# Expert tiles of a mixture-of-experts layer: x preparation of a later tile moved behind the rows for the second product

## The edit

Three moves, all inside the loop over expert tiles. ScalarE makes the x high part of tile i+4 after the sum of squares of tile i, where it made it ahead of that. VectorE makes the x low part of tile i+4 after the low part of h of tile i, at the end of the tile, where it made it right after the product h. SyncE issues the transpose of h of tile i first, then that of x of tile i+4. No instruction is added or removed.

```diff
@@ SyncE
                 for b in range(LAST if last else U):
                     i = j * U + b
+                    turn_h(i, b)
                     if i + X_AHEAD < TILES:
                         turn_x(i + X_AHEAD, b)
-                    turn_h(i, b)
                     if not (static and i < AHEAD):
                         store_y(i - AHEAD)
@@ ScalarE
                     gate_out(i, b, first=static and i < 2)
+                    h_square(i, b)
                     if i + X_AHEAD < TILES:
                         x_high_e(i + X_AHEAD)
-                    h_square(i, b)
                     if i >= AHEAD:
                         y_rows(i - AHEAD)
@@ VectorE
                 V.scalar_tensor_tensor(h, ps_gu[b][:, M:2 * M], inv_gu[:, bass.ds(i, 1)], g, ALU.mult, ALU.mult
                                        ).then_inc(eh_ok, 1)
-                if i + X_AHEAD < TILES:
-                    x_low_e(i + X_AHEAD, b)
-
                 c = slice(b, b + 1)
                 dve.wait_ge(hsq_ok, i + 1)
@@
                 V.scalar_tensor_tensor(hrow[:, b % 2, 1, :], h, h_scale[:, c], hrow[:, b % 2, 0, :], ALU.mult, ALU.subtract
                                        ).then_inc(ehlo_ok, 1)
+                if i + X_AHEAD < TILES:
+                    x_low_e(i + X_AHEAD, b)
```

## The computation

```python
gp = leaky(einsum('th,ehm->etm', x, w_gate))
up = einsum('th,ehm->etm', x, w_up)
y_all = einsum('etm,emh->eth', gp * up, w_down)
y_sel = y_all[topk_idx, arange(T)[:, None], :]
y = (y_sel * topk_w[..., None]).sum(1)
p = leaky(x @ sw_gate) * (x @ sw_up) @ sw_down
return x + y + p
```

## Baseline

| what | value |
|---|---|
| time, median of 3 runs | 591.35 us (591.05 to 592.6) |
| profiled execution, its own time | 587.91 us |
| its span | 586.1 us |
| TensorE busy | 568.5 us (97%) |
| VectorE busy | 412.4 us (70%) |
| ScalarE busy | 309.3 us (53%) |
| GpSimd busy | 172.5 us (29%) |
| DMA, mean | 249 GB/s |

### Profiler output for the unedited kernel

One profiled execution on the slowest core, in us unless ns is written; L12 is line 12 of the kernel. 1 busy time (PEld: TensorE's weight loads), 2 busy tenths in 40 slices (PEclk: granted clock), 3 DMA queues, 4 the chain that ended last, 5 costly groups with the idle time before them and its releaser, 6 DMA issues.

```text
span 586.1 us, 9625 instructions
## 1 busy us (share of the span) xinstructions
PE 568.5 (97%) x2594; PEld 280.3 (48%) x2594; DVE 412.4 (70%) x911; ACT 309.3 (53%) x595; POOL 172.5 (29%) x247
## 2 busy tenths in 40 slices
PE   5899999999999999999999999999999999999997
PEld 1224746556473444444434444444444465655646
DVE  2588788777887676667566666666664278797976
ACT  2667858243535676677676666666655221122220
POOL 0000000000344233323233322333200388776850
PEclk9999999999999999999999999999999999999999
DMA  8999949835638999999999999999993677989792
GB/s 284 401 385 377 334 144 323 286 109 181 229 83 186 245 264 252 262 260 263 228 251 247 259 210 232 247 233 261 237 203 100 231 235 232 369 314 349 239 328 82
DMA packets 176545, 145.86 MB, mean 249 GB/s; under 512 B 119728, under 2 KB 136112, under 8 KB 176496
## 3 DMA queue, kind: packets, MB, share of 16 engines
q1 hardware_dynamic: 165696, 109.85, 70.1%
q0 software_dynamic: 10800, 35.40, 20.3%
HBM read 89.24 MB, written 28.05 MB: 200 GB/s over the span
## 4 chain that ended last, share of the span: by engine, by line
PE 49%; DMA 14%; DVE 13%; SPq 9%; POOL 6%; ACT 5%; issue 4%; DVEq 0%; POOLq 0%; ACTq 0%
PE bank L1248 16%; PE bank L1182 14%; PE bank L1264 9%; PE bank L1197 6%; POOL wexp L575 5%; DMA htx<-in_xT 3%; SPq L448 3%; SPq L441 3%; PE bank L1161 2%; DMA wexp<-in_xT 2%; DVE wexp L806 2%; DMA htx<-in_w_up 2%; DMA htx<-gs_t 2%; DMA area<-in_w_up 1%; DVE gs_t L976 1%
## 5 line engine op out<-in xcount | busy, mean ns | idle before, releaser
L1264 PE MATMUL bank<-wexp,htx 128*128 x426 | 103.3, 379 | 2.9 <-issue 1.8
L1248 PE MATMUL bank<-wexp,xb 128*128 x432 | 99.0, 379 | 0.7 <-issue 0.7
L1248 PE MATMUL bank<-wexp,area 128*128 x420 | 96.4, 379 | 0.0
L1182 PE MATMUL bank<-xb,swgu 128*128 128x512 f16 x384 | 83.7, 379 | 0.4 <-DVE xb L853 0.4
L536 POOL COPY idx_e<-slot_tok 128x1 int32<-128x1 int32 x71 | 14.8, 209 | 235.1 <-DVE xb L988 119.4
L1182 PE MATMUL bank<-htx,swgu 128*128 128x512 f16 x384 | 83.7, 379 | 0.0
L540 POOL DMA_INDIRECT area<-in_x,idx_e x71 | 72.4, 1019 | 13.9 <-POOL idx_e L536 10.8
L575 POOL DMA_INDIRECT wexp<-slot_rows,idx_c x64 | 70.6, 1104 | 18.4 <-issue 11.6
L1264 PEld LDWEIGHTS bank<-wexp,htx 128*128 128x128 f16 x426 | 41.0, 98 | 55.1 <-issue 7.1
L1248 PEld LDWEIGHTS bank<-wexp,xb 128*128 128x128 f16 x432 | 41.7, 98 | 53.1 <-issue 4.0
L1248 PEld LDWEIGHTS bank<-wexp,area 128*128 128x128 f16 x420 | 40.8, 98 | 50.0 <-issue 1.5
(11 more groups left out here) (157 smaller groups left out, 687.4 us busy)
## 6 DMA issues: line engine op xcount, KB each, us to landing
slot_rows<-area SPq DMA_DIRECT2D x71, 256.0 KB, 3.6
htx<-in_xT SPq DMA_DIRECT2D x5, 1024.0 KB, 10.2
wexp<-in_w_gate SPq DMA_DIRECT2D x9, 512.0 KB, 8.8
wexp<-in_w_up SPq DMA_DIRECT2D x9, 512.0 KB, 9.6
area<-in_w_down SPq DMA_DIRECT2D x9, 512.0 KB, 5.8
wexp<-in_xT SPq DMA_DIRECT2D x4, 1024.0 KB, 13.9
acc<-in_xT SPq DMA_DIRECT2D x4, 1024.0 KB, 9.2
acc<-in_x SPq DMA_DIRECT2D x4, 1024.0 KB, 5.8
```

Source lines behind the costliest of these rows:

```text
L1182: last = mm(ps[b][:, :], swgu[:, which, wp, k, m * P:(m + 1) * P], xhl[:, xp, k, :], start=n == 0, stop=n == 3 * KH - 1)
L1248: last = mm(ps_gu[b][:, :], xts[b][:, xp * KH + k, :], w, start=n == 0, stop=n == 3 * KH - 1)
L1264: last = mm(ps_y[b][:, :], hts[:, b, hp * KM + m, :], w, start=n == 0, stop=n == 3 * KM - 1)
```

## Timing with the edit

The edit cost 4.7% of the run time.

| | before | after |
|---|---|---|
| time, median of four runs | 591.62 us (591.05 to 592.6) | 619.58 us (618.34 to 620.55) |
| ratio | | 1.047, 95% interval 1.0443 to 1.0496 |
| profiled execution, its span | 586.1 us | 618.7 us |
| expert stage, first to last leaky (L1055) | 273.75 us | 302.78 us |

The change makes the kernel slower by 28 us. All of that lies in the expert stage, which grew by 29.0 us from the first of its 71 leakys to the last (176.49 to 450.24 us before, 180.83 to 483.61 after). The profiled execution of before was also some 4 us short ahead of this stage, so the spans differ by more than the medians do.

A forecast was written before the change was run, and what follows sets the result against it. TensorE's 3.89 us a tile bounds the kernel before; after, the ScalarE-VectorE series of about 4.23 us does. Plus 23 us for the loop and 6 for splits, less about 4 and 3, was put at about +24: 615 us, range 602 to 629.

The forecast's parts named there:

- The loop: Expert stage, ScalarE and VectorE in series: 4.49 us a tile by durations, about 4.23 with overlaps, above TensorE's 3.89.
- Tiles with an extra split: Ten expert tiles: an added VectorE instruction like the x low part, some 0.65 us each, 6 us.
- Late pieces: Expert stage: VectorE's waits for late pieces, 8.5 us in all, may no longer be hidden.
- the longer loop: Expert stage: the loop exceeds TensorE's 3.89 us by about 0.34 us for each of 67 tiles, 23 us.
- the last four tiles: End of the expert stage: these tiles have no x work and win back about 4 us.
- pauses that TensorE already had: Expert stage: 3 us of pauses TensorE has already, taken off the added time.

## Review

### Why the prediction was right, and which of its terms were off

The forecast was 615 us (602 to 629), 24 us more than before, and 619.58 us were measured. The main cause, shown by runs: ScalarE and VectorE work on one tile in turn, each waiting for the other, and the move on ScalarE put the x high part into this series, ahead of the copy of the down product and the high part of h, and the x low part closes the same series on VectorE. One turn of it, from the leaky of one tile to that of the next, takes 4.23 us, TensorE needs 3.89 us a tile, so TensorE starves in a stage that it had filled. With ScalarE's order put back in the changed kernel (x high part ahead of the sum of squares) the turn is 3.61 us and the time 600.62 us instead of 619.58; with all three moves kept and only the copy of the down product taken out of the series the turn is 3.65 us and the time 598.85 us; with ScalarE's move alone, in the kernel before, the turn is 4.18 us and the time 616.25 us. The x parts had been nearly free before, since they ran in gaps of the series: it turned in 2.95 us when nothing held it, x work included.

- **The loop.** The prediction added the x high part, the low part of h and the x low part to the 2.56 us from leaky to the low part of h, and took off overlaps: 4.23 us. Measured: 4.23 us in 53 of the 70 intervals. That VectorE takes its instructions in order is what the trace shows: it stands idle for 1.05 us ahead of the low part of h, while the x low part behind it already has its data. The Trainium skill states in the table at the head of its page "TensorE: Matmul & The Clock Gate" that ScalarE and VectorE have strict first-in first-out queues; for VectorE the trace agrees, as that 1.05 us in each tile shows.
- **Tiles with an extra split.** In ten tiles the two engines also split a piece of later operands. Forecast were 0.65 us more in each; measured 4.90 against 4.23, 0.67 us.
- **Late pieces.** The prediction said that VectorE's waits for late pieces, the parts of later operands that are loaded during the first 34 tiles (8.5 us in one line), may no longer be hidden. They went away: ScalarE, which had waited 7.9 us in all for the last four loads, waits 0.3 us. The loads are now issued 13.4 us apart in the mean, 11.9 before, which gives each more time.
- **What was taken off and what was left out.** This was the mis-sized term. For the longer loop the forecast had 23 us and for the splits 6, and 7 us were to come off: 4 for the last four tiles and 3 for pauses that TensorE already had. As written these terms add up to 22 us, not 24. Measured in the stage, the longer loop gave 21.6 us over 63 intervals and the splits 6.7. The last tiles gave back 2.8 us (three intervals at 2.95), two tiles at the start 0.5, and the 70 intervals of before were 1.7 us longer than TensorE's 3.886 each. Against that stood 3.4 us of one long pause and 2.2 us of the first interval (6.06 us; 5.73 before, so most of this is in the 1.7 too), neither of which had been counted. So 29 us came in the stage and 28 in the medians. The 2 us between 22 and 24 stand in no term; that they brought the forecast nearer was luck.
- **The long pause.** At 367 us TensorE stood for 3.09 us until an x transpose landed, and then its 12 matmuls took 5.30 us instead of 2.75: the granted clock from 367.30 to 372.40 us was 0.50, the 1.2 GHz level, after a stretch at 0.95 (360 to 367 us) in which it was busy for 4.21 of 7 us. ScalarE then waited 3.68 us for its bank. The Trainium skill says in "What's actually happening" on its page "TensorE: Matmul & The Clock Gate" that a clock gate follows how busy the engine has been recently; the trace agrees, since from 374 to 400 us, without pauses, the granted clock was 1.00.
- **Silent in the prediction: SyncE.** Its sum put nothing down for SyncE's swap and gave no reason, and by its reasoning VectorE's move alone would have been harmless too, as the series is then 3.62 us. The first holds inside the changed kernel only: with the x transpose issued first again there the kernel took 623.18 us, so it was luck that the silence cost nothing. In the kernel before, SyncE's swap alone costs 1.4% (599.24 us). In its profiled execution the stage was 15.5 us longer; VectorE's waits for late pieces grew from 17.1 to 25.4 us there, about half of that, and ScalarE once waited 4.2 us for an x row buffer to be transposed. That the h transpose in front holds back the loads queued behind it fits this, and was not tested by itself. VectorE's move alone took 616.02 us, through another loop: with x still first on SyncE, the h transpose waits for the x low part, and the high part of h two tiles later waits for that transpose (20.5 us in 19 waits). With SyncE's swap added the kernel took 600.62 us and had no such wait. The costs of the three moves do not add: 25 us for ScalarE's alone, 24 to 26 for VectorE's and 9 for SyncE's, 28 together. That the slowest loop hides the others fits this.

What stays open: with ScalarE's order put back 9 us of the loss remain, and with only the copy of the down product moved 8. In both kernels nearly all of the lost time lies in the first 34 tiles. A turn of 3.6 us leaves 0.3 us under TensorE's 3.89 to make up for late pieces, against 0.93 us before, and with one split of 0.67 us in three tiles hardly anything is left over. VectorE's waits for late pieces were 8.6 and 7.9 us in these kernels, shorter than the 17.1 of before, which the kernel before made up for; that speaks for the smaller reserve. But SyncE's swap alone costs as much, and with ScalarE's order put back ScalarE also waits 6.0 us for x row buffers to be transposed. No run separates these. The changed kernel with only VectorE's order put back was not run.

TensorE's waits would have misled. After the change they name x transposes for 18.9 us; with x transposed first again they name h transposes for 20.9 us, at almost the same time (623.18 us). The Trainium skill advises in "Identifying the Most-Contended Engine" on its page "Perfetto Trace Analysis" to take the engine with the highest occupancy as the bottleneck, with TensorE judged by other measures than its busy time. Here the busy shares after the change were 94% for TensorE, 67% for VectorE and 49% for ScalarE over the whole span, and 92%, 59% and 58% from 250 to 460 us, within the stage. The pace there was set by the last two together, which alternated without either being full, so no single share points at the cause; the measurement decides.

### What to carry to other kernels

Where two engines hand one tile to and fro, look for the loop: follow one instruction to the same instruction of the next tile, and add up starts, not busy shares. Work that is independent of the tile is free only while it fills a gap in which its engine waits for the other; the same instruction a place later lengthens the loop by almost its full duration (here from 3.61 to 4.23 us for an instruction of 0.71 us), and once the loop passes the bound engine's time per tile, every tile pays the difference. An undo of one part says what that part costs among the others, not what it costs by itself, so a reordering on several engines wants both kinds of run.

### What was not expected of the hardware

The swap of two transposing DMA issues on SyncE cost 1.4% by itself (0.7 to 2.2%), with the same DMAs, bytes and loop of ScalarE and VectorE. And the transposes are a slow link: the issue of one took about 1.2 us on SyncE, and the median time from issue to landing of an h transpose was 3.7 us in the changed kernel (2.3 to 6.6), nearly one tile of TensorE.
